# Two recurrent layers turned round: weights stationary in two tiles of 64 columns, transposed states moved

**Profiler page.** The page is one execution under the profiler, slowest core; times in us unless marked ns, Lnnn a source line. Parts: engine busy times, 40 slices in busy tenths (PEclk is TensorE's granted clock), DMA queues, the critical chain, the costliest instruction groups (busy, mean ns, idle before and its releaser), DMA issues.

```text
span 989.6 us, 26367 instructions
## 1 busy us (share of the span) xinstructions
PE 948.9 (96%) x9556; PEld 722.3 (73%) x9556; DVE 574.0 (58%) x1458; ACT 493.9 (50%) x1302; POOL 213.3 (22%) x361
## 2 busy tenths in 40 slices
PE   9779999999999999999999988999999999999897
PEld 6557878788878878778778886766766767766555
DVE  2755866766776766757668652444444444444656
ACT  1245565655655556555655643444444444444563
POOL 2022221322222132231322231111111111111220
PEclk9989999999999999999999999999999999999998
DMA  9521221321222122222221051112212100000005
GB/s 307 168 66 22 66 69 38 102 49 47 81 42 85 42 47 80 64 42 64 64 43 43 1 149 24 35 36 45 45 34 46 26 13 13 13 13 16 10 1 170
DMA packets 72721, 57.49 MB, mean 58 GB/s; under 512 B 41441, under 2 KB 57313, under 8 KB 72673
## 3 DMA queue, kind: packets, MB, share of 16 engines
q1 hardware_dynamic: 72672, 56.84, 22.0%
HBM read 35.71 MB, written 12.71 MB: 49 GB/s over the span
## 4 chain that ended last, share of the span: by engine, by line
PE 83%; DVE 6%; issue 3%; ACT 2%; POOL 0%; ACTq 0%; DVEq 0%; POOLq 0%
PE psum L495 17%; PE psum L1321 12%; PE psum L1330 10%; PE psum L501 6%; PE psum L482 3%; PE psum L489 3%; PE psum L1181 3%; PE psum L1226 3%; PE psum L1188 2%; PE psum L1200 2%; PE psum L1240 2%; PE psum L1339 2%; PE psum L1282 2%; PE psum L1285 2%; PE psum L1258 1%
## 5 line engine op out<-in xcount | busy, mean ns | idle before, releaser
L495 PE MATMUL psum<-arena 128*64 128x384 f32 x1024 | 198.9, 485 | 0.6 <-DVE arena L701 0.6
L1321 PE MATMUL psum<-arena 128*128 128x128 f32 x1024 | 122.5, 278 | 2.6 <-ACT arena L1665 2.0
L1321 PEld LDWEIGHTS psum<-arena 128*128 128x128 f32 x1024 | 116.7, 192 | 5.7 <-issue 3.5
L501 PEld LDWEIGHTS psum<-arena 128*64 128x64 f32 x1024 | 69.5, 134 | 68.7 <-issue 68.7
L1330 PE MATMUL psum<-arena 128*128 128x256 f32 x512 | 118.9, 385 | 0.6 <-ACT arena L1695 0.6
L1484 DVE TENSOR_REDUCE arena<-psum 128x16 f32<-128x1024 f32 x32 | 39.2, 1224 | 116.2 <-PE psum L1232 116.2
L1330 PEld LDWEIGHTS psum<-arena 128*128 128x128 f32 x512 | 94.6, 190 | 13.6 <-ACT arena L1695 0.8
L831 ACT ACTIVATE arena<-psum 128x256 f32<-128x256 f32 x64 | 24.6, 384 | 144.9 <-PE psum L495 144.9
L501 PE MATMUL psum<-arena 128*64 128x128 f32 x1024 | 88.8, 271 | 0.0
L1695 ACT ACTIVATE arena<-psum,arena 128x128 f32<-128x128 f32 x256 | 71.9, 372 | 26.7 <-PE psum L1321 26.6
L1766 POOL TENSOR_TENSOR arena<-arena 128x256 f32<-128x256 f32 x32 | 23.3, 729 | 286.2 <-DVE arena L1520 286.2
(11 more groups left out here) (172 smaller groups left out, 1914.0 us busy)
## 6 DMA issues: line engine op xcount, KB each, us to landing
arena<-in_xT SPq DMA_DIRECT2D x16, 512.0 KB, 4.0
vw_dram<-arena SPq DMA_DIRECT2D x32, 256.0 KB, 3.9
arena<-vw_dram SPq DMA_DIRECT2D x64, 128.0 KB, 2.7
arena<-arena SPq DMA_DIRECT2D x64, 64.0 KB, 2.4
arena<-in_x_nat SPq DMA_DIRECT2D x8, 512.0 KB, 4.1
arena<-arena SPq DMA_DIRECT2D x128, 32.0 KB, 2.9
arena<-taps_dram SPq DMA_DIRECT2D x16, 256.0 KB, 3.5
out<-arena SPq DMA_DIRECT2D x16, 256.0 KB, 2.3
```

Source lines behind the costliest of these rows:

```text
L495: x = mm(psum[64 * h:64 * h + 64, 2 + r, 0:3 * P], src[:, k, :], w[:, k, 0:3, h * P:(h + 1) * P], start=False, stop=w is wh2 and k == 1, s ...
L501: x = mm(psum[64 * h:64 * h + 64, 6 + r, 0:P], src[:, k, :], w[:, k, 3, h * P:(h + 1) * P], start=False, stop=w is wh2 and k == 1, skip_gr ...
L1321: x = mm(psum[:, 6 + half, j * P:(j + 1) * P], w1[:, k, f * P:(f + 1) * P], x1T[:, k, :], start=k == 0, stop=k == 1)
```

**Starting point.**

- time, median of 3 runs: 993.54 us (990.2 to 993.85)
- profiled execution, its own time / span: 991.38 / 989.6 us
- mean granted TensorE clock: 0.991
- TensorE matmul busy: 948.9 us, 96%
- TensorE weight load busy (overlaps): 722.3 us, 73%
- DVE busy: 574.0 us, 58%
- ScalarE busy: 493.9 us, 50%
- GpSimd busy: 213.3 us, 22%

**Reference program.**

```python
def _L1_cond_ref(x, h0, Wx, Wh, b):          # Wx, Wh: 256 x 256
    xW_t = jnp.swapaxes(jnp.einsum('ntd,dh->nth', x, Wx) + b, 0, 1)
    def step(prev_h, xw):
        next_h = jnp.tanh(prev_h @ Wh + xw)
        return (next_h, next_h)
    ...
def _L2_cond_ref(x, h0, Wx, Wh, b):          # Wx, Wh: 256 x 1024, gates i, f, o, g
    def step(carry, xw_t):
        prev_h, prev_c = carry
        a = xw_t + prev_h @ Wh
        i, f, o = sigmoid(a[:, :256]), sigmoid(a[:, 256:512]), sigmoid(a[:, 512:768])
        g = tanh(a[:, 768:])
        next_c = f * prev_c + i * g
        next_h = o * tanh(next_c)
        return ((next_h, next_c), next_h)
    ...
x = x + _L0_cond_ref(x, cond_1024, ...)
x = x + _L1_cond_ref(x, cond_1024, L1_cond_Wx, L1_cond_Wh, L1_cond_b)
x = x + _L2_cond_ref(x, cond_1024, L2_cond_Wx, L2_cond_Wh, L2_cond_b)
x = x + _L3_cond_ref(x, cond_1024[:, None, :], ...)
```

**Modification.** The roles in the recurrent products are exchanged. The weights are now the stationary side, 128 x 128 blocks split in two column tiles of 64 columns (`COLS`), and the transposed state is moved, 64 columns. The result has channels on the partitions and is already transposed, so the two turns, their PSUM banks and DVE's two copies are gone: ScalarE writes h1 and DVE writes h2 straight into the transposed tiles. A bias now differs by partition and is spread over the 64 sequences when it is copied to PSUM; its loads change accordingly.

```diff
@@ -309,11 +309,10 @@
         x2s = [carve(KT, B), carve(KT, B)]
         x3s = [carve(KT, B), carve(KT, B)]
         h1T, h2T = carve(KT, B), carve(KT, B)
-        h1n = carve(P)
         if_, gg = carve(2, P), carve(P)
         og = carve(P)
-        cc, fc, ig, tc, h2n = carve(P), carve(P), carve(P), carve(P), carve(P)
-        seeds1, seeds2 = carve(P), carve(4, P)
+        cc, fc, ig, tc = carve(P), carve(P), carve(P), carve(P)
+        seeds1, seeds2 = carve(KT), carve(4, KT)
 
         taken[0] = buffers
         conv = carve(B, P)
...
@@ -379,6 +374,7 @@
         GATES = (slice(0, 2), slice(0, 2)), (slice(2, 3), slice(3, 4)), (slice(3, 4), slice(2, 3))
         LD2 = 16 * 16
         TOE = 8
+        COLS = 64
         LD3 = 16 * 11
         STEPS = T
 
@@ -411,13 +407,11 @@
                 sp.dma_start(dst, src).then_inc(landed, 16)
 
             sp.wait_ge(pv_ps, UNITS)
-            for h in range(2):
-                rows = slice(64 * h, 64 * h + 64)
-                load(ld_bias, seeds1[rows], bass.AP(a["L1_cond_b"].tensor, h * P, [[0, 64], [1, P]]))
-                for dst, src in GATES:
-                    load(ld_bias, seeds2[rows, dst],
-                         bass.AP(a["L2_cond_b"].tensor, src.start * D + h * P,
-                                 [[0, 64], [D, src.stop - src.start], [1, P]]))
+            sp.dma_start(seeds1, a["L1_cond_b"].rearrange("(k p) -> p k", p=P),
+                         allow_slow_non_contiguous=True).then_inc(ld_bias, 16)
+            for dst, src in GATES:
+                sp.dma_start(seeds2[:, dst], a["L2_cond_b"].rearrange("(g k p) -> p g k", p=P, k=KT)[:, src],
+                             allow_slow_non_contiguous=True).then_inc(ld_bias, 16)
             load(ld2, wx1, a["L1_cond_Wx"].rearrange(kp, p=P))
             load(ld2, wh1, a["L1_cond_Wh"].rearrange(kp, p=P))
             load(ld2, h1T, a["condT"].rearrange(kp, p=P))
@@ -470,60 +464,44 @@
         def pe_tail(pe):
             mm = pe.matmul
 
-            def halves(bank, n):
-                return [psum[64 * h:64 * h + 64, bank, 0:n] for h in range(2)]
-
+            def product(bank, at, w, k, src, stop):
+                for c in range(P // COLS):
+                    x = mm(psum[COLS * c:COLS * c + COLS, bank, at:at + B], w[:, COLS * c:COLS * c + COLS], src[:, k, :],
+                           start=False, stop=stop, skip_group_check=True)
+                return x
 
             def l1_x(t, r):
                 pe.wait_ge(x1s_done, t + 1)
                 pe.wait_ge(seed1_done, t + 1)
-                for k in range(KT):
-                    for h, o in enumerate(halves(r, P)):
-                        mm(o, x1s[r][:, k, :], wx1[:, k, h * P:(h + 1) * P], start=False, stop=False,
-                           skip_group_check=True)
+                for m in range(KT):
+                    for k in range(KT):
+                        product(r, m * B, wx1[:, k, m * P:(m + 1) * P], k, x1s[r], False)
 
             def l1_h(t, r):
-                pe.wait_ge(h1t_done, t)
-                for k in range(KT):
-                    for h, o in enumerate(halves(r, P)):
-                        x = mm(o, h1T[:, k, :], wh1[:, k, h * P:(h + 1) * P], start=False, stop=k == 1,
-                               skip_group_check=True)
+                pe.wait_ge(h1_done, t)
+                for m in range(KT):
+                    for k in range(KT):
+                        x = product(r, m * B, wh1[:, k, m * P:(m + 1) * P], k, h1T, k == 1)
                 x.then_inc(a1_ps, 1)
 
-            def l2_ifg(r, k, src, w):
-                for h in range(2):
-                    x = mm(psum[64 * h:64 * h + 64, 2 + r, 0:3 * P], src[:, k, :], w[:, k, 0:3, h * P:(h + 1) * P],
-                           start=False, stop=w is wh2 and k == 1, skip_group_check=True)
+            def l2_ifg(r, src, w):
+                for g in range(3):
+                    for m in range(KT):
+                        for k in range(KT):
+                            x = product(2 + r, (2 * g + m) * B, w[:, k, g, m * P:(m + 1) * P], k, src,
+                                        w is wh2 and k == 1)
                 return x
 
-            def l2_o(r, k, src, w):
-                for h in range(2):
-                    x = mm(psum[64 * h:64 * h + 64, 6 + r, 0:P], src[:, k, :], w[:, k, 3, h * P:(h + 1) * P],
-                           start=False, stop=w is wh2 and k == 1, skip_group_check=True)
+            def l2_o(r, src, w):
+                for m in range(KT):
+                    for k in range(KT):
+                        x = product(6 + r, m * B, w[:, k, 3, m * P:(m + 1) * P], k, src, w is wh2 and k == 1)
                 return x
 
             def l2_h(t, r):
-                pe.wait_ge(h2t_done, t)
-                l2_ifg(r, 0, h2T, wh2)
-                l2_ifg(r, 1, h2T, wh2).then_inc(a2_ps, 1)
-                l2_o(r, 0, h2T, wh2)
-                l2_o(r, 1, h2T, wh2).then_inc(ao_ps, 1)
-
-            def turn_h1(t):
-                pe.wait_ge(h1_done, t + 1)
-                pe.wait_ge(h1t_done, t)
-                pe.wait_ge(x2_done, t)
-                for c in range(2):
-                    x = mm(psum[64 * c:64 * c + 64, 4, 0:P], h1n[:, 64 * c:64 * c + 64], ident, start=True, stop=True)
-                x.then_inc(h1t_ps, 1)
-
-            def turn_h2(t):
-                pe.wait_ge(h2_done, t + 1)
-                pe.wait_ge(h2t_done, t)
-                pe.wait_ge(x3_done, t)
-                for c in range(2):
-                    x = mm(psum[64 * c:64 * c + 64, 5, 0:P], h2n[:, 64 * c:64 * c + 64], ident, start=True, stop=True)
-                x.then_inc(h2t_ps, 1)
+                pe.wait_ge(h2_done, t)
+                l2_ifg(r, h2T, wh2).then_inc(a2_ps, 1)
+                l2_o(r, h2T, wh2).then_inc(ao_ps, 1)
 
             def input_rows(j, steps):
                 if steps.stop == T:
@@ -571,17 +549,8 @@
                     pe.wait_ge(seed2_done, t + 1)
                     pe.wait_ge(seedo_done, t + 1)
                     apart(pe)
-                    l2_ifg(r, 0, x2s[r], wx2)
-                    l2_o(r, 0, x2s[r], wx2)
-                if before(t, T):
-                    l2_ifg(r, 1, x2s[r], wx2)
-                    l2_o(r, 1, x2s[r], wx2)
-                if isinstance(t, int) and t == 1:
-                    pe.wait_ge(cp_done, 1)
-                if since(t, 1):
-                    turn_h2(t - 1)
-                if before(t, T - 1):
-                    turn_h1(t + 1)
+                    l2_ifg(r, x2s[r], wx2)
+                    l2_o(r, x2s[r], wx2)
                 if before(t, T - 2):
                     l1_x(t + 2, r)
                 if isinstance(t, int) and t == T:
@@ -594,7 +563,6 @@
             l1_x(1, 1)
             pe.wait_ge(xout_done, KT * UNITS)
             mark_banks(pe, 3)
-            turn_h1(0)
             pe.wait_ge(ld_cp, 16)
             for k in range(KT):
                 x = pe.transpose(psum[:, 5, k * P:(k + 1) * P], cp_rows[:, k * P:(k + 1) * P], ident)
@@ -677,49 +645,36 @@
                 dve.wait_ge(ig_done, t + 1)
                 tt(cc, fc, ig, ALU.add).then_inc(c_done, 1)
 
-            h1T_ps = psum[:, 4, 0:P].rearrange("p (k b) -> p k b", k=KT)
-
-            def copy_h1(t):
-                dve.wait_ge(h1t_ps, t + 1)
-                dve.wait_ge(h1t_done, t)
-                dve.tensor_copy(h1T, h1T_ps).then_inc(h1t_done, 1)
-
             def layer1_out(t, r):
                 dve.wait_ge(ao_ps, count(t - 1))
                 dve.wait_ge(x3_done, count(t - 1))
                 dve.wait_ge(x1s_done, t + 1)
-                tt(x2s[r], h1T_ps, x1s[r], ALU.add).then_inc(x2_done, 1)
+                dve.wait_ge(h1_done, t + 1)
+                tt(x2s[r], h1T, x1s[r], ALU.add).then_inc(x2_done, 1)
 
             def hidden(t, r):
 
                 dve.wait_ge(tc_done, t + 1)
-                dve.wait_ge(h2t_ps, t)
                 dve.wait_ge(og_done, t + 1)
-                tt(h2n, og, tc, ALU.mult).then_inc(h2_done, 1)
-                dve.wait_ge(h2t_ps, t + 1)
-                dve.wait_ge(h2t_done, t)
-                dve.tensor_copy(h2T, h2T_ps).then_inc(h2t_done, 1)
-
-            h2T_ps = psum[:, 5, 0:P].rearrange("p (k b) -> p k b", k=KT)
+                dve.wait_ge(x3_done, t)
+                tt(h2T.rearrange("p k b -> p (k b)"), og, tc, ALU.mult).then_inc(h2_done, 1)
 
             def layer2_out(t, r):
                 dve.wait_ge(st_x3r[r], 16 * (t - r))
                 dve.wait_ge(x3all_done, count(t - 1))
                 dve.wait_ge(x2_done, t + 1)
-                tt(x3s[r], h2T_ps, x2s[r], ALU.add).then_inc(x3_done, 1)
+                dve.wait_ge(h2_done, t + 1)
+                tt(x3s[r], h2T, x2s[r], ALU.add).then_inc(x3_done, 1)
 
             def step(t, r):
                 if since(t, 1):
                     cell(t - 1)
                     hidden(t - 1, 1 - r)
-                if before(t, T - 1):
-                    copy_h1(t + 1)
```

(20 more changed lines are left out.)

**After the run.** Run time went down by 0.72%.

| | before | after |
|---|---|---|
| time, median of 7 runs | 993.66 us (990.2 to 997.07) | 986.09 us (983.54 to 989.23) |
| ratio after / before | | 0.9928, 95% interval 0.9905 to 0.9952 |
| span of the profiled execution | 989.6 us | 984.3 us |
| mean granted TensorE clock | 0.991 | 0.987 |
| weight load records / busy | 9556 / 722.3 us | 16212 / 809.5 us |

The kernel is 0.7% faster.

What follows compares the result with a forecast made beforehand. TensorE was taken to bound the recurrent steps: 0.44 us per step saved by removing the turns, over half given back by weight loads, net 6 to 17 us, nearer the small end. Forecast 985 us, 8 times in 10 between 973 and 998.

Steps and rivals of the forecast that it cites:

- TensorE alone sets the time of a step: Recurrent stage: TensorE is busy for all 4.77 us of a step; ScalarE, DVE and POOL each for less than half.
- the turns are worth 0.44 us per step: Recurrent steps: removing two turning products of 0.22 us each saves 0.44 us per step, 28 us over 64 steps.
- loads set the pace, not columns: Recurrent products: 160 weight loads per step in place of 56 take 4.5 to 4.67 us, giving back over half of 0.44 us.
- 28 ns as the bare load: Weight loads with hardly any columns to move (8) came at (0.73 - 0.14)/21 = 28 ns each.
- 29.2 ns as the load with its columns: Upper load pace, from 64x64 tiles moving 64 columns: 14.6 ns over four tiles, so 29 ns over two.
- The forecast of 0.10 to 0.27 us saved per step: Net gain per recurrent step, 6 to 17 us in all, nearer the small end as columns and loads must overlap.
- The strongest way to a slower kernel: First load bare behind three or four waits per step (0.14 us each), or worse 128-row overlap: 5.0 us steps, about 1008 us; slower 0.14.
- DVE's two copies are not on the path: Recurrent steps: the change also removes two DVE copies, which are off the path; no gain was counted for them.
- nothing changes outside the steps: Rest of the kernel outside the recurrent steps: no change in time.

**Why the prediction was right: the steps stay bound by TensorE, and weight loads take back most of the turns.**

The kernel went from 993.66 to 986.09 us, 7.6 us less. The forecast was 985 us with 973 to 998 us as the range.

- **Main cause.** The change takes two products with the identity out of every step, and they were bare TensorE time. Put back into the changed kernel they cost 28.4 us (1014.52 against 986.09). It pays 21 us of that back, because every weight load now serves 64 moved columns, and the load takes longer than the columns: a step has 160 loads at 29.1 ns, 4.66 us, where it took 4.77 us. With half as many loads and the same number of moved columns the kernel took 964.63 us, 21.5 us less. It is the load and not a fixed time per record: 58 ns of its tile for 64 columns, whether 32 or 64 columns are moved, and 111 to 112 ns for 128 columns, whether 64 or 128 are moved.
- **That TensorE alone sets the time of a step** held before and after. It is busy for all of 150 us in the middle of the stage, and no recurrent wait shows: the 2.1 us from the first gate to the new h2 are covered by 3.3 us of products that do not need it. At 4.38 us per step (half of the loads) they were still covered.
- **That the turns are worth 0.44 us per step** held: 27 us over the stage by the trace in which they were put back, against the 28 us forecast.
- **That loads set the pace, not columns,** held, and more strictly than forecast. The prediction took 28 ns as the bare load and 29.2 ns as the load with its columns. Moving 32 columns in place of 64 left 5147 loads in 150 us where there were 5148: 29.1 ns is the load itself, and columns up to 64 came free with it. The forecast of 0.10 to 0.27 us saved per step was right only at its lower end (0.11 measured). It leaned to that end because columns and loads share a tile, and that was not the reason: 32 moved columns gave the same pace as 64. So the 985 us came out closer than its own argument earned, and part of that is luck.
- **Where the 28 ns came from.** It was read as (0.73 - 0.14)/21 from 22 loads in a short row. In the changed kernel a row of 22 loads also spans 0.73 us at a true pace of 29.1 ns:

```profile
699.89 0.73 PEld L469 LDWEIGHTS psum<-arena 128*64 128x64 f32 x22
```

  The single records explain it: the loads of the two tiles start in pairs, 12 ns apart, with 58 ns from pair to pair. 22 loads are 11 pairs, so the row spans 10 x 58 + 12 + 138 ns = 0.73 us, and dividing by 21 gives too little. The long stretch gives the pace without this error.
- **The strongest way to a slower kernel**, that the first load behind each wait is laid bare or that 128-row tiles overlap worse, did not show. The step came out at 160 x 29.1 ns with nothing left over, so waits that are already fulfilled cost nothing visible, and two tiles of 128 rows overlap as well as the four 64x64 tiles of the convolution do (there a load every 14.6 ns over four tiles, 58 ns per tile).
- **That DVE's two copies are not on the path** held in all steps but the last two, where TensorE waited 0.17 and 0.40 us for the copy of h2. There the change gained about 0.6 us that the forecast had not counted.
- **That nothing changes outside the steps** held within what can be seen: the rest of the span is 1.9 us longer, by 2.45 us in layer 0, whose work is the same. The granted clock there was 0.86 and 0.80 between 25 and 75 us, where it had been 0.93 and 0.86; two later kernels with the same layer 0 had the old values and were through with it no later than the kernel before.

The Trainium skill, on the page "TensorE: Matmul & The Clock Gate", section "LDWEIGHTS (loading the stationary operand)", gives a weight load as its number of columns over 1.2 in nanoseconds, whatever its rows: 53 ns for 64 columns and 107 ns for 128. The traces agree in form and lie 5 ns above it per tile: 58 ns for 64 columns (twice 29.1), 112 ns for 128. By that rule the step would be 160 x 53.3/2 = 4.27 us, 32 us off the kernel before and not 7.6; this is an estimate from that page of the Trainium skill, and the measured pace decides against it.

The page "TensorEngine Tiling (Array Packing)" of the Trainium skill, section "Key Properties", says that different tiles can load weights and multiply in parallel. This case shows it for two column tiles over the same 128 rows: a load takes 58 ns on its tile, and one is finished every 29.1 ns.

**What to carry to other kernels.**

For float32 products, count the columns loaded as well as the columns moved. A record that loads 64 columns into one of two column tiles took 58 ns of that tile whether 32 or 64 columns were moved, so turning a product round until each load serves only 64 columns uses the engine at its load rate; serve 128 moved columns per load where the recurrence allows it. That took 54.7 ns per record over two tiles, and nearly all of it is columns: in the kernel before a record that moved three times as many, 384, took 163 ns (four in 0.65 us). A turn by the identity on a saturated TensorE costs its full length, and removing it pays only by what the new layout doesn't give back. Read a pace from a stretch of thousands of records, not from twenty.

**What the runs showed of the hardware that I had not expected.**

- With 128x128 tiles loaded back to back and 64 columns moved for each, the granted clock fell from 1.00 to 0.50 (from 2.4 to 1.2 GHz) within 3 us of the first product, although TensorE had no gap in between. It stayed there to the end of the products, 1.1 ms later, while the profile counts TensorE as 100% busy; it was back at 1.00 within 4 us of the last of them, while layer 3's matmuls of 504 moved columns ran. The same tiles with 128 moved columns kept 1.00, and so did two 64-column tiles with 64 or even 32 moved columns each. So one edit of a tile width cost 792 us, two thirds of it by the clock: 5120 records would take 568 us at 111 ns, and took 1091 us. What the clock goes by was not settled. The idle 1.34 us before the first product stand in the kernels that kept 1.00 too. Moving half as many columns as are loaded is not enough by itself: the run with 32 columns moved for 64 loaded kept 1.00. The kernel with the fall was run once.
- DVE's addition that forms the input of layer 2 takes 420 to 427 ns in 58 of the 64 steps of the changed kernel, where it took 293 ns with one operand in PSUM. In those 58 a GpSimd copy begins 9 to 16 ns before it. In the other six, with all operands in SBUF as well, no copy runs beside it (two) or the copy begins 75 to 160 ns after it (four), and the addition takes 293 to 296 ns. The first pair of rows is of the six, the second of the 58:

```profile
628.39 0.30 DVE L653 TENSOR_TENSOR arena<-arena 128x128 f32<-128x128 f32 x1
628.55 0.41 POOL L905 COPY arena<-arena 128x128 f32 x1 [3.84 <-DVE arena L667]
...
699.62 0.43 POOL L905 COPY arena<-arena 128x128 f32 x1 [3.29 <-DVE arena L667]
699.63 0.42 DVE L653 TENSOR_TENSOR arena<-arena 128x128 f32<-128x128 f32 x1 [0.27 <-DVE arena L667]
```

  So the operand's place is not the cause; the longer time goes with a GpSimd copy that has just begun. It is off the path here.
